# Dot products, normalisations, leaky parts, sums of x and one weight load in other steps at the borders of the aggregations

## The chip, the cores and the metric

One core of one Trainium2 chip runs the kernel. The metric is the time of one execution in device microseconds, lower is better.

## The reference, cut to what matters

Four graph layers over 1,250 nodes of 1,024 features and 21,250 edges (20,000 and one loop for each node), each followed by a residual sum and a layer norm.

```python
x = layernorm(x + L0(x))   # x1 = x @ W1 + b1; four tanh-gated aggregations; concat [x1, gnn_out]
x = layernorm(x + L1(x))   # h = relu(x @ W_self0 + mean(x) @ W_neigh0 + b0)
                           # out = h @ W_self1 + mean(h) @ W_neigh1 + b1
x = layernorm(x + L2(x))   # below
x = layernorm(x + L3(x))   # relu(norm-weighted segment_sum of (x @ W) + b)
...
def L2(x):                 # attention
    h = x @ W
    al, ar = h @ a_l, h @ a_r
    e = exp(-leaky_relu(al[src] + ar[dst], 0.1))
    rowsum = segment_sum(e, src)
    return elu(segment_sum(e[:, None] * h[dst], src) / (rowsum[:, None] + 1e-5))
```

## The kernel before

The nodes are ten tiles of 125. The edges become a matrix of counts of 1,250 x 1,250, so each aggregation (`ag`, numbers 0 to 3) is a matrix product with it, and each layer's product with a weight matrix (`sw`, numbers 0 to 5) is split into seven half-size products by five pairs of tiles, 35 jobs, from sums and differences of quarters of the operands (`node_sums`, `weight_sums`). Every f32 operand is split into a high part, cast by ScalarE, and a low part, subtracted by VectorE, and TensorE multiplies three combinations. The jobs stand in one list, `sw0 sw1 ag0 sw2 sw3 ag1 sw4 ag2 sw5 ag3` behind the gate layers, and an aggregation's jobs go by tile and half, half 1 first. Tables such as `APPLY_AT`, `S_AT`, `DOTS_AT`, `XPOS` and `TILE_EXP` name the job at which an engine does each piece of side work; each engine runs its own instructions in the order of the jobs and waits on semaphores for the others. At job j VectorE does in turn its part of the job, the low parts of later operands (`ahead`), and then side work (`behind`).

Of the kernel before, what the change touches and what calls it, by code (L numbers as in the profile page):

```python
# [9 lines left out]
NT = N // T  # L10
# [71 lines left out]
def schedule():  # L82

    jobs = [Job("x1", n) for n in range(NT)]
    for k in range(4):
        jobs += [Job("gate", d, k) for d in range(NT)]
    for kind, n in ORDER:
        if kind == "sw":
            jobs += [Job("sw", w=n, p=p, t=t) for p in range(NP) for t in range(NH)]
        else:  # L90
            jobs += [Job("ag", d, a=n, f=f) for d in range(NT) for f in (1, 0)]
    return jobs


JOBS = schedule()
NJ = len(JOBS)
J0 = {k: next(j for j, job in enumerate(JOBS) if job.kind == "gate" and job.layer == k) for k in range(4)}
LAST_GATE = J0[3] + NT - 1
SJ = [[[next(j for j, o in enumerate(JOBS) if o.kind == "sw" and (o.w, o.p, o.t) == (w, p, t)) for t in range(NH)]
       for p in range(NP)] for w in range(6)]  # L100
AJ = [[[next(j for j, o in enumerate(JOBS) if o.kind == "ag" and (o.a, o.d, o.f) == (a, d, f)) for f in range(2)]
       for d in range(NT)] for a in range(4)]
# [14 lines left out]
def before(j, us):  # L117

    return max(k for k in range(j) if START[k + 1] <= START[j] - us)
# [70 lines left out]
SLAB_AT, PAIR_LOAD = {}, {}  # L190
for _P in range(6 * NP):
    _w, _p = divmod(_P, NP)
    _before = SJ[_w][0][0] - 1
    if _p == 0 and JOBS[_before].kind != "sw":
        for _k in range(4):
            SLAB_AT.setdefault(_before - 2 + (JOBS[_before].kind == "gate" and _k > 1), []).append(4 * _P + _k)
        for _i in range(2):
            PAIR_LOAD.setdefault(_before - 4, []).append(2 * _P + _i)
        continue
    _w1, _p1 = divmod(_P - 1, NP)  # L200
    for _k in range(4):
        SLAB_AT.setdefault(SJ[_w1][_p1][_k] - 1, []).append(4 * _P + _k)
    if _p == 1 and JOBS[_before].kind != "sw":
        for _i in range(2):
            PAIR_LOAD.setdefault(_before - 1, []).append(2 * _P + _i)
        continue
    _w2, _p2 = divmod(_P - 2, NP)
    for _i in range(2):
        PAIR_LOAD.setdefault(SJ[_w2][_p2][2 + 2 * _i] - 1, []).append(2 * _P + _i)
# [28 lines left out]
XPOS, APPLY_AT = {}, {}  # L238
for _d in range(NT):
    _last = _d == NT - 1  # L240
    XPOS[0, _d] = J0[3] + _d + 3 if _d < 7 else LAST_GATE + 2 * _d - 13
    XPOS[1, _d] = SJ[2][0][1] if _last else AJ[0][_d + 1][1]
    XPOS[2, _d] = SJ[4][0][3] if _last else AJ[1][_d + 1][0]
    XPOS[3, _d] = SJ[5][0][4] if _last else AJ[2][_d + 1][0]
    APPLY_AT.setdefault(SJ[4][0][1] if _last else AJ[1][_d + 1][1], []).append((1, _d))
    APPLY_AT.setdefault(SJ[5][0][2] if _last else AJ[2][_d + 1][1], []).append((2, _d))
    APPLY_AT.setdefault(NJ - 1 if _last else AJ[3][_d + 1][1], []).append((3, _d))
APPLY_AT.setdefault(LAST_GATE, []).append((0, 8))
APPLY_AT.setdefault(LAST_GATE + 2, []).append((0, 9))
S_JOB = [J0[3] + 6, J0[3] + 8, LAST_GATE + 2, LAST_GATE + 4, LAST_GATE + 6,  # L250
         AJ[0][4][0], AJ[0][6][0], AJ[0][8][0], AJ[0][9][0], SJ[2][0][2],
         AJ[1][5][1], AJ[1][7][1], AJ[1][9][1], SJ[4][0][0], SJ[4][0][4],
         AJ[2][5][1], AJ[2][7][1], AJ[2][9][1], SJ[5][0][0], SJ[5][1][0]]
NS = len(S_JOB)
X1_AT, S_AT, S_STORE = {}, {}, {}
for _n, _j in enumerate(S_JOB):
    S_AT.setdefault(_j, []).append(_n)
# [1 line left out]
    if _n % NH >= 3:  # L259
        X1_AT.setdefault(before(_j, 14.0) if _n >= NH else J0[3] + 3 + _n % NH, []).append(_n)  # L260

DOTS_AT = {(SJ[4][0][2] if d == NT - 1 else AJ[1][d + 1][0]): d for d in range(NT)}
ATT_ROW = {d: AJ[1][d + 2][0] if d < NT - 2 else SJ[4][0][2] if d == NT - 2 else SJ[4][1][1] for d in range(NT)}
WC_POS = [SJ[2][2][n] for n in range(4)]
WC_LOAD = {AJ[0][k][1]: k for k in range(8)}
WC_AT = {AJ[0][0][1] + 2 * k + 1 + i: (k, i) for k in range(8) for i in range(2)}

TILE_AT, TILE_LOW, TILE_SUM, TILE_EXP, AR_LOAD = {}, {}, {}, {}, {}
LOW_TILE = [_d % 3 for _d in range(NT)]
for _a in range(4):  # L270
    for _d in range(NT):
        _j = AJ[_a][_d][1]
        if _a == 2:
            TILE_SUM.setdefault(before(_j, 27.0), []).append(_d)
            TILE_EXP.setdefault(before(_j, 19.5), []).append(_d)
        TILE_AT.setdefault(before(_j, 12.0 if _a == 2 else 9.0), []).append((_a, _d))
        TILE_LOW.setdefault(SJ[4][6][2] if (_a, _d) == (2, 0) else before(_j, 12.0 if _a == 2 else 9.0), []).append((_a, _d))
        AR_LOAD.setdefault(before(_j, 28.0 if _a == 2 else 16.0), []).append((_a, _d))
# [71 lines left out]
def places():  # L350
# [6 lines left out]
    def add(at, j, group):  # L357
        at.setdefault(j, []).append(len(groups))
        prev["group", len(groups)] = last.get(group.bank)
        last[group.bank] = ("group", len(groups))  # L360
        groups.append(group)

    for j, job in enumerate(JOBS):
# [11 lines left out]
        for d in range(NT):  # L375
            if ATT_ROW[d] == j:
                add(after, j, Group("att", 5 if job.kind == "ag" else 6 + d % 2, d))
# [42 lines left out]
def gnn_program(nc, xT, x, es, ed, W1, b1, gw, gb, Ws0, Wn0, b0, Ws1, Wn1, bb1, W2, a2, W3, b3, out):  # L420
# [24 lines left out]
    with ctx:  # L445
# [1371 lines left out]
        def vector_program(_):  # L1817
# [294 lines left out]
            def node_sums(n):  # L2112

                I, t, b, w, o = sums_at(n)
                a, x5 = (XT[(NT * I + rows_[t]) % 2][:].rearrange("p k n -> p (k n)") for rows_ in (TOP, BOTTOM))
                q.wait_ge(s_te, TE[X_GROUP[I, BOTTOM[t]]])
                if b:
                    a = w
                    q.wait_ge(d_x1[b], 16 * (I + 1))
                    if I == 0:  # L2120
                        q.wait_ge(s_xo, 4 + 2 * b)
                elif n % NH:
                    stored_sums(q, n - 1)
                elif I:
                    stored_sums(q, n - 3)
                if n in (0, 15):
                    q.wait_ge(d_ts, 16 * (24 if n else 4))
                chain("v", ve.tensor_tensor(o[:, QW:2 * QW], x5[:, 0:QW], x5[:, QW:2 * QW], ALU.add))
                chain("v", ve.tensor_tensor(o[:, 0:QW], a[:, 0:QW], x5[:, 0:QW], ALU.subtract))
                mine()  # L2130
                chain("v", ve.tensor_tensor(w[:, 0:QW], o[:, QW:2 * QW], a[:, 0:QW], ALU.subtract))
                mine()
                ve.tensor_tensor(w[:, QW:2 * QW], a[:, QW:2 * QW], w[:, 0:QW], ALU.subtract).then_inc(s_sum4, 1)

            def weight_sums(m, which):

                b = TB[m // 4 in (1, 2, 3, 4)]
                q.wait_ge(d_tb, 32 * (m + 1))
                for i in which:
                    o, x, y = ((0, 1, 0), (1, 3, 1), (3, 3, 0), (2, 2, 3))[i]  # L2140
                    if i:
                        q.wait_ge(s_tsum, 4 * m + i)
                    ve.tensor_tensor(b[:, o, :], b[:, x, :], b[:, y, :], ALU.subtract).then_inc(s_tsum, 1)
# [5 lines left out]
            def slab_lower(s):  # L2149
                P, k = divmod(s, 4)  # L2150
                h = slab_set(P)
                q.wait_ge(s_sh, s + 1)
                ve.tensor_tensor(SL[h][k][:], WS[k], SH[h][k][:].bitcast(f32), ALU.subtract).then_inc(s_sl, 1)
# [20 lines left out]
            def leak(d):  # L2174
                t = TATT[d]
                q.wait_ge(s_sum, d + 1)
                ve.scalar_tensor_tensor(t, t, 0.1, t, ALU.mult, ALU.max).then_inc(s_leak, 1)

            def att_times(d):
                t, i = TATT[d], ar_index(2, d)  # L2180
                ar_landed(q, i)
                q.wait_ge(s_exp, d + 1)
                ve.scalar_tensor_tensor(t, t, FMAX, Ar[i % 2][:], ALU.min, ALU.mult).then_inc(s_mul, 1)
# [11 lines left out]
            def behind(j):  # L2195

                for s in SLAB_AT.get(j, []):
                    slab_lower(s)
                for m, which in SUM_AT.get(j, []):
                    weight_sums(m, which)  # L2200
                for d in TILE_EXP.get(j, []):
                    att_times(d)
                for d in TILE_SUM.get(j, []):
                    leak(d)
                if JOBS[j].p or JOBS[j].kind == "ag":
                    for n in S_AT.get(j, []):
                        node_sums(n)
                if j in DOTS_AT:
                    dots(DOTS_AT[j])
                if j in WC_AT:  # L2210
                    wc_step(*WC_AT[j])
# [351 lines left out]
```

## Time and profile before

| what | value |
|---|---|
| median of 3 runs | 1486.83 us (1482.96 to 1493.5) |
| profiled execution, its own time | 1483.43 us |
| its span in the profile | 1481.6 us |
| mean granted TensorE clock | 0.992 |
| PE, busy | 1445.4 us (98%) |
| DVE, busy | 1071.0 us (72%) |
| ACT, busy | 803.9 us (54%) |
| POOL, busy | 241.7 us (16%) |
| chain of waits: PE, DVE, ACT, DMA | 75%, 10%, 8%, 3% |

The span is what the profiler shows of one execution; the time of that execution is a little longer. PE is TensorE, DVE is VectorE, ACT is ScalarE, POOL is GpSimd. Busy shares are averages over the whole span. The chain of waits is followed back from the last instruction to what released each one.

### The profile page before, as it was taken

The page shows a single profiled execution, that of the slowest core. Times are in us where ns is not written, and L with a number is a line of the kernel's source. Part 1 is how long each engine was busy: PE and PEld are TensorE (multiplying, and loading weights), DVE is VectorE, ACT ScalarE, POOL GpSimd, SP SyncE. Part 2 cuts the span into 40 slices and gives each one's busy share as a digit, 9 for nine tenths or more (in the row PEclk, how much of TensorE's full clock was granted, in tenths as well). Part 3 has the DMA queues.
Part 4 walks back from the last instruction along what each step waited for, and adds up shares of the span by engine and source line. Part 5 has one row for each costly group of instructions (what it writes and reads, how often), then busy time and mean ns, then how long its engine had stood idle before and what let it go on. Part 6 is the DMA issues. An engine that isn't in the chain of part 4 may idle for free.

```text
span 1481.6 us, 19654 instructions
## 1 busy us (share of the span) xinstructions
PE 1445.4 (98%) x6625; PEld 1160.3 (78%) x6625; DVE 1071.0 (72%) x1765; ACT 803.9 (54%) x1568; POOL 241.7 (16%) x329
## 2 busy tenths in 40 slices
PE   7999999999999999999999999998999999999997
PEld 6887877877877777888787777886777888877776
DVE  9888889887865677556657676788668787566555
ACT  7677776767755355333453553334655666555221
POOL 0110022233410000000100001553002443100011
PEclk9999999999999999999999999998999999999999
DMA  6334175335899988457899783688645655765343
GB/s 201 114 124 157 35 243 177 102 121 179 308 354 346 368 310 274 149 188 249 271 328 356 264 313 114 231 300 301 209 139 161 198 189 214 258 198 164 101 146 91
DMA packets 143762, 316.44 MB, mean 214 GB/s; under 512 B 26474, under 2 KB 53604, under 8 KB 140584
## 3 DMA queue, kind: packets, MB, share of 16 engines
q1 hardware_dynamic: 126366, 255.83, 51.5%
q10 hardware_dynamic: 17290, 59.26, 10.9%
q8 instruction: 60, 0.98, 0.3%
q14 instruction: 46, 0.38, 0.1%
HBM read 205.93 MB, written 109.10 MB: 213 GB/s over the span
## 4 chain that ended last, share of the span: by engine, by line
PE 75%; DVE 10%; ACT 8%; DMA 3%; issue 3%; POOL 1%; ACTq 0%; SPq 0%; DVEq 0%; POOLq 0%
PE bank L1279 12%; PE bank L1280 11%; PE bank L1281 11%; PE bank L1296 11%; PE bank L1307 8%; ACT Tt L1429 4%; PE bank L1300 3%; PE bank L1298 3%; PE bank L1251 3%; PE bank L1248 3%; PE bank L1249 3%; DVE Tt L1852 2%; PE bank L1367 2%; PE bank L1176 2%; DMA us<-xt_d 1%
## 5 line engine op out<-in xcount | busy, mean ns | idle before, releaser
L2147 DVE TENSOR_TENSOR ul<-us,uh 128x500 fp32r<-128x500 f32 x210 | 142.4, 680 | 150.7 <-ACT uh L1574 150.3
L1296 PE MATMUL bank<-Zh,Mh 125*125 125x512 f32 (+1 forms) x610 | 238.9, 393 | 0.0
L1574 ACT CAST uh<-us 128x500 fp32r<-128x500 f32 x210 | 127.9, 611 | 122.0 <-PE bank L1281 55.9
L1279 PE MATMUL bank<-s0h,uh 128*125 128x512 f32 x440 | 176.5, 401 | 6.8 <-DVE ul L2147 5.9
L1280 PE MATMUL bank<-s0l,uh 128*125 128x512 f32 x440 | 175.1, 398 | 0.0
L1281 PE MATMUL bank<-s0h,ul 128*125 128x512 f32 x440 | 174.9, 398 | 0.0
L1279 PE MATMUL bank<-s1h,uh 128*125 128x512 f32 x400 | 159.9, 400 | 4.3 <-DVE R L1941 4.3
L1307 PE MATMUL bank<-Zl,Mh 125*125 125x512 f32 (+1 forms) x410 | 158.6, 389 | 0.0
L1280 PE MATMUL bank<-s1l,uh 128*125 128x512 f32 x400 | 158.4, 396 | 0.0
L1281 PE MATMUL bank<-s1h,ul 128*125 128x512 f32 x400 | 157.9, 395 | 0.0
L1296 PEld LDWEIGHTS bank<-Zh,Mh 125*125 125x125 f32 x610 | 113.1, 185 | 27.0
L1429 ACT ACTIVATE Tt<-PB,Q 125x125 f32<-125x125 f32 x400 | 120.7, 387 | 1.9 <-ACT XO L1454 1.9
L1279 PEld LDWEIGHTS bank<-s0h,uh 128*125 128x125 f32 x440 | 82.8, 188 | 29.8 <-issue 9.1
L1281 PEld LDWEIGHTS bank<-s0h,ul 128*125 128x125 f32 x440 | 82.5, 188 | 21.3
L1280 PEld LDWEIGHTS bank<-s0l,uh 128*125 128x125 f32 x440 | 82.7, 188 | 20.0
L1279 PEld LDWEIGHTS bank<-s1h,uh 128*125 128x125 f32 x400 | 74.9, 187 | 24.0 <-DVE R L1941 5.6
L1307 PEld LDWEIGHTS bank<-Zl,Mh 125*125 125x125 f32 x410 | 76.0, 185 | 18.1
L1281 PEld LDWEIGHTS bank<-s1h,ul 128*125 128x125 f32 x400 | 74.6, 186 | 19.2
L1280 PEld LDWEIGHTS bank<-s1l,uh 128*125 128x125 f32 x400 | 74.8, 187 | 18.0
L1852 DVE TENSOR_TENSOR Tt<-Tt,Ar 125x1250 f32<-125x1250 f32 (+2 forms) x48 | 65.5, 1370 | 31.2 <-ACT Tt L1429 31.0
L1251 PE MATMUL bank<-ZBh,Ml 125*125 125x512 f32 x200 | 79.5, 398 | 1.6 <-DVE Ml L1839 1.4
L2417 POOL TENSOR_TENSOR mv<-mv,half 125x1 f32<-125x1 f32 x39 | 40.5, 1040 | 247.8 <-DVE mv L1899 247.4
(224 smaller groups left out, 3197.2 us busy)
## 6 DMA issues: line engine op xcount, KB each, us to landing
us<-s_d SPq DMA_DIRECT2D x120, 250.0 KB, 4.2
t_d<-TB SPq DMA_DIRECT2D x24, 1024.0 KB, 5.3
WSA<-t_d SPq DMA_DIRECT2D x48, 512.0 KB, 5.2
us<-xt_d SPq DMA_DIRECT2D x90, 250.0 KB, 4.9
Ar<-a_d SPq DMA_DIRECT2D x70, 312.5 KB, 3.1
xt_d<-XT ACTq DMA_DIRECT2D x40, 500.0 KB, 4.7
x_d<-XO ACTq DMA_DIRECT2D x30, 512.0 KB, 3.9
R<-x_d SPq DMA_DIRECT2D x60, 256.0 KB, 3.8
```

Of the source, the lines that this page charges most:

```text
L1248: te.matmul(o, Mh[i][:, s, :], zh, start=(n == 0), stop=False)
L1249: te.matmul(o, Mh[i][:, s, :], zl, start=False, stop=False)
L1251: m = te.matmul(o, Ml[i][:, s, :], zh, start=False, stop=(n == NT - 1))
L1279: te.matmul(o, a, SH[h][k][:], start=(new and k == 0), stop=False, skip_group_check=not new)
L1280: te.matmul(o, a, SL[h][k][:], start=False, stop=False, skip_group_check=not new)
L1281: m = te.matmul(o, b, SH[h][k][:], start=False, stop=(k == 3), skip_group_check=not new)
L1296: te.matmul(o, hi_[:, s, :], zh, start=(s == 0), stop=False)
L1307: m = te.matmul(o, hi_[:, s, :], zl, start=False, stop=(s == NT - 1))
L1429: m = ac.activation(t[:, s, :], PB[:, d, :], ACT.Tanh, bias=PQ[k % 2][1][:, s:s + 1])
L1574: ac.copy(uh[U_RING[u]][:], us[U_RING[u]][:]).then_inc(s_uh, 1)
L1852: ve.tensor_tensor(t[:, blocks, :], t[:, blocks, :], Ar[a % 2][:, blocks, :], ALU.mult).then_inc(s_mul, 1)
L2147: ve.tensor_tensor(ul[U_RING[u]][:], us[U_RING[u]][:], uh[U_RING[u]][:].bitcast(f32), ALU.subtract).then_inc(s_ul, 1)
```

## The change

It edits entries of the tables that say at which job a piece of side work is done. At the end of aggregation 1, tile 8 is normalised (`APPLY_AT`), turned (`XPOS`) and multiplied with the attention vectors (`DOTS_AT`) in later jobs, and tile 9's dot products and the turned row of tiles 8 and 9 (`ATT_ROW`) come later too. In product 5, tile 9 is turned and the last sums of x are formed one job earlier, and one sum of x near the last gate layer is formed a job earlier. The first half of the second set of weights after an aggregation is loaded one job earlier. VectorE's leaky parts and multiplications with the counts for aggregation 2 move one job on where the following job is one of a product. ScalarE's tables `TILE_SUM` and `TILE_EXP` stay as they are. No operation is added or taken away.

```diff
--- before.py
+++ after.py
@@ -202,7 +202,7 @@
         SLAB_AT.setdefault(SJ[_w1][_p1][_k] - 1, []).append(4 * _P + _k)
     if _p == 1 and JOBS[_before].kind != "sw":
         for _i in range(2):
-            PAIR_LOAD.setdefault(_before - 1, []).append(2 * _P + _i)
+            PAIR_LOAD.setdefault(_before - 1 - (JOBS[_before].kind == "ag" and _i == 0), []).append(2 * _P + _i)
         continue
     _w2, _p2 = divmod(_P - 2, NP)
     for _i in range(2):
@@ -240,17 +240,17 @@
     _last = _d == NT - 1
     XPOS[0, _d] = J0[3] + _d + 3 if _d < 7 else LAST_GATE + 2 * _d - 13
     XPOS[1, _d] = SJ[2][0][1] if _last else AJ[0][_d + 1][1]
-    XPOS[2, _d] = SJ[4][0][3] if _last else AJ[1][_d + 1][0]
-    XPOS[3, _d] = SJ[5][0][4] if _last else AJ[2][_d + 1][0]
-    APPLY_AT.setdefault(SJ[4][0][1] if _last else AJ[1][_d + 1][1], []).append((1, _d))
+    XPOS[2, _d] = SJ[4][0][3] if _last else AJ[1][_d + 1][0] if _d < 8 else SJ[4][0][0]
+    XPOS[3, _d] = SJ[5][0][3] if _last else AJ[2][_d + 1][0]
+    APPLY_AT.setdefault(SJ[4][0][1] if _last else AJ[1][_d + 1][1] if _d < 8 else AJ[1][9][0], []).append((1, _d))
     APPLY_AT.setdefault(SJ[5][0][2] if _last else AJ[2][_d + 1][1], []).append((2, _d))
     APPLY_AT.setdefault(NJ - 1 if _last else AJ[3][_d + 1][1], []).append((3, _d))
 APPLY_AT.setdefault(LAST_GATE, []).append((0, 8))
 APPLY_AT.setdefault(LAST_GATE + 2, []).append((0, 9))
-S_JOB = [J0[3] + 6, J0[3] + 8, LAST_GATE + 2, LAST_GATE + 4, LAST_GATE + 6,
+S_JOB = [J0[3] + 6, J0[3] + 8, LAST_GATE + 1, LAST_GATE + 4, LAST_GATE + 6,
          AJ[0][4][0], AJ[0][6][0], AJ[0][8][0], AJ[0][9][0], SJ[2][0][2],
          AJ[1][5][1], AJ[1][7][1], AJ[1][9][1], SJ[4][0][0], SJ[4][0][4],
-         AJ[2][5][1], AJ[2][7][1], AJ[2][9][1], SJ[5][0][0], SJ[5][1][0]]
+         AJ[2][5][1], AJ[2][7][1], AJ[2][9][1], SJ[5][0][0], SJ[5][0][4]]
 NS = len(S_JOB)
 X1_AT, S_AT, S_STORE = {}, {}, {}
 for _n, _j in enumerate(S_JOB):
@@ -259,13 +259,13 @@
     if _n % NH >= 3:
         X1_AT.setdefault(before(_j, 14.0) if _n >= NH else J0[3] + 3 + _n % NH, []).append(_n)
 
-DOTS_AT = {(SJ[4][0][2] if d == NT - 1 else AJ[1][d + 1][0]): d for d in range(NT)}
-ATT_ROW = {d: AJ[1][d + 2][0] if d < NT - 2 else SJ[4][0][2] if d == NT - 2 else SJ[4][1][1] for d in range(NT)}
+DOTS_AT = {(SJ[4][2][2 * (d - 8)] if d >= NT - 2 else AJ[1][d + 1][0]): d for d in range(NT)}
+ATT_ROW = {d: AJ[1][d + 2][0] if d < NT - 2 else SJ[4][d - 6][3 * (9 - d)] for d in range(NT)}
 WC_POS = [SJ[2][2][n] for n in range(4)]
 WC_LOAD = {AJ[0][k][1]: k for k in range(8)}
 WC_AT = {AJ[0][0][1] + 2 * k + 1 + i: (k, i) for k in range(8) for i in range(2)}
 
-TILE_AT, TILE_LOW, TILE_SUM, TILE_EXP, AR_LOAD = {}, {}, {}, {}, {}
+TILE_AT, TILE_LOW, TILE_SUM, TILE_EXP, MUL_AT, AR_LOAD, LEAK_AT = {}, {}, {}, {}, {}, {}, {}
 LOW_TILE = [_d % 3 for _d in range(NT)]
 for _a in range(4):
     for _d in range(NT):
@@ -273,6 +273,8 @@
         if _a == 2:
             TILE_SUM.setdefault(before(_j, 27.0), []).append(_d)
             TILE_EXP.setdefault(before(_j, 19.5), []).append(_d)
+            MUL_AT.setdefault(before(_j, 19.5) + (JOBS[before(_j, 19.5) + 1].kind == "sw"), []).append(_d)
+            LEAK_AT.setdefault(before(_j, 27.0) + (JOBS[before(_j, 27.0) + 1].kind == "sw"), []).append(_d)
         TILE_AT.setdefault(before(_j, 12.0 if _a == 2 else 9.0), []).append((_a, _d))
         TILE_LOW.setdefault(SJ[4][6][2] if (_a, _d) == (2, 0) else before(_j, 12.0 if _a == 2 else 9.0), []).append((_a, _d))
         AR_LOAD.setdefault(before(_j, 28.0 if _a == 2 else 16.0), []).append((_a, _d))
@@ -2198,9 +2200,9 @@
                     slab_lower(s)
                 for m, which in SUM_AT.get(j, []):
                     weight_sums(m, which)
-                for d in TILE_EXP.get(j, []):
+                for d in MUL_AT.get(j, []):
                     att_times(d)
-                for d in TILE_SUM.get(j, []):
+                for d in LEAK_AT.get(j, []):
                     leak(d)
                 if JOBS[j].p or JOBS[j].kind == "ag":
                     for n in S_AT.get(j, []):
```

## Rows read from the trace of the kernel before

**Rows 1.** Busy time by windows; columns: us, PE, PEld, DVE, ACT, POOL, PEclk, DMA.
```profile
1000.00:1020.00 20.00, 17.81 (x80) 14.28 (x79) 16.08 (x25) 7.83 (x15) 7.68 (x9) 0.91 0.72 265
1020.00:1040.00 20.00, 17.13 (x66) 13.21 (x65) 16.69 (x30) 9.66 (x19) 4.42 (x6) 0.83 0.91 335
...
1080.00:1120.00 40.00, 37.01 (x157) 28.69 (x156) 29.59 (x42) 25.08 (x54) 3.02 (x3) 0.99 0.45 122
...
1280.00:1320.00 40.00, 37.32 (x159) 29.28 (x158) 27.31 (x45) 22.82 (x41) 3.87 (x6) 0.96 0.81 290
```

**Rows 2.** Waits of TensorE, 1000 to 1034 us: total, times, longest (us).
```profile
PE bank L1279 <- DVE ul L2147: 2.9, 1, 2.9
PE bank L1367 <- ACT XO L1454: 2.2, 1, 2.2
```

**Rows 3.** Timeline of VectorE, 1010 to 1034 us: start us, us, instruction.
```profile
1021.64 1.23 DVE L2095 CUSTOM_DVE_ANT_0 GSF<-XO,GW 125x1024 bf16<-125x1024 f32 x1
...
1022.91 1.23 DVE L2098 CUSTOM_DVE_ANT_0 GSF<-XO,GW 125x1024 bf16<-125x1024 f32 x1
...
1026.67 0.67 DVE L2147 TENSOR_TENSOR ul<-us,uh 128x500 fp32r<-128x500 f32 x1
```

## The prediction

> TensorE bounds the kernel: it is busy for 1445 of 1481.6 us. The change alters no arithmetic, so it can win only what TensorE loses at the borders: idle time, and time at the lower clock behind it. The costliest border is the one from the second aggregation to the fifth matrix product. From 1000 to 1040 us TensorE idles 2.19 + 2.87 = 5.1 us, and granted clocks of 0.91 and 0.83 cost up to 20 x 0.09 + 20 x 0.17 = 5.2 us more [rows 1].
>
> The two waits there are for the normalised tile 8 (2.2 us) and for a low part of an operand unit (2.9 us) [rows 2]. The change transposes tile 8 one product later, which frees TensorE of the first wait, and normalises it after the casts of the first units, so that their low parts come 1 to 2 us earlier. It moves tile 8's dot products, two VectorE operations of 1.23 us, from ahead of the low part that the second wait is for [rows 3]; that part comes about 2.4 us earlier from this, and more from the earlier start. I expect 1 to 2 us of idle time to stay, since VectorE still does node sums there: 3 to 4 us of idle time and about 3 us of clock are won, 6.5 us.
>
> At the border into the third aggregation TensorE idles 3.0 us [rows 1]; the multiplications with the counts, ahead of a low part that it waits for, come one step later: about 1.5 us won. At the border into the last product it idles 2.7 us and loses up to 40 x 0.04 = 1.6 us of clock [rows 1]; there the slow piece is a transfer that comes after the sums of x, and one transposition and one weight load go out a step earlier: 1 us, uncertain in sign. The early sums of x and the other moves lie off the path: 0.
>
> Sum: 9 us, from 1486.8 to about 1478 us. The strongest way to be slower is that the sums of x, which need tile 8's transposition, now hold VectorE up until TensorE has done it a product later: the low parts behind them come late, and wait and low clock repeat at two borders, near 1493 us.
>
> I predict 1478 us, range 1471 to 1486. Faster by over 1% has a chance of 0.12, within 1% 0.84, slower by over 1% 0.04.

## The result and the profile after

The changed kernel takes 1470.08 us (median of 6 runs, 1467.83 to 1472.22) against 1484.79 us (6 runs) for the kernel before on the same chip: 14.7 us less by the medians. The ratio of the runs is 0.9892, 95% interval 0.9869 to 0.9916, which would be 16 us. The profiled execution took 1468.32 us, with a span of 1466.5 us. TensorE is busy for 1438.5 us of it, 6.9 us less than before with the same 6625 matmuls, and idle for 28.0 instead of 36.2 us. So the 15.1 us between the two spans are 8.2 us of idle time and 6.9 us of faster matmuls.

These are the windows of the kernel after that answer to [rows 1]; the columns are the same.

```profile
1000.00:1020.00 20.00, 17.60 (x74) 13.78 (x73) 19.41 (x31) 7.36 (x13) 9.12 (x14) 0.91 0.82 294
1020.00:1040.00 20.00, 19.66 (x89) 15.34 (x88) 15.49 (x26) 14.23 (x26) 1.00 (x1) 1.00 0.98 353
1080.00:1120.00 40.00, 38.30 (x166) 29.88 (x165) 32.16 (x44) 25.09 (x53) 7.04 (x6) 1.00 0.48 133
1280.00:1320.00 40.00, 39.10 (x169) 30.73 (x168) 25.76 (x41) 24.79 (x45) 0.00 (x0) 1.00 0.72 235
```

Idle time falls from 5.1 to 2.7 us, from 3.0 to 1.7 and from 2.7 to 0.9, and three of the four windows now have the full clock. The later windows hold somewhat later work than in the kernel before, which is 4 to 12 us behind there; the stretches below correct for that. One window that the prediction did not look at changed as well. First the kernel before, then the kernel after:

```profile
700.00:760.00 60.00, 57.75 (x260) 46.41 (x259) 38.37 (x62) 28.29 (x53) 4.39 (x1) 0.97 0.87 297
```
```profile
700.00:760.00 60.00, 60.00 (x278) 48.30 (x276) 42.42 (x67) 31.54 (x58) 4.39 (x1) 1.00 0.90 311
```

TensorE's waits in the kernel before, 700 to 760 us (total, times, longest), are a single one, for the activation (`relu`) of tile 9:

```profile
PE bank L1367 <- ACT Y L1676: 2.3, 1, 2.3
```

ScalarE's timeline of the kernel before shows what that activation stood behind:

```profile
708.43 0.61 ACT L1574 CAST uh<-us 128x500 fp32r<-128x500 f32 x1 [0.36 <-PE bank L1307]
714.86 0.62 ACT L1596 CAST s0h<-WSA 128x512 fp32r<-128x512 f32 x1 [5.82 <-DMA WSA<-in_Ws]
715.38 0.63 ACT L1676 ACTIVATE Y<-Y 125x512 f32<-125x512 f32 x1
```

and the kernel after:

```profile
708.44 0.61 ACT L1576 CAST uh<-us 128x500 fp32r<-128x500 f32 x1 [0.36 <-PE bank L1309]
708.96 0.62 ACT L1598 CAST s0h<-WSA 128x512 fp32r<-128x512 f32 x1
709.97 0.63 ACT L1678 ACTIVATE Y<-Y 125x512 f32<-125x512 f32 x1 [0.39 <-DVE Y L2032]
```

ScalarE runs in order. In the kernel before it stood 5.82 us for weights (`WSA`) with the activation, whose input was ready at about 710 us, behind it. The weights were asked for late, as the timelines of the DMA issues (SPq) show, before and then after:

```profile
698.64 0.42 SPq L845 DMA_DIRECT2D R<-own_d  x1
699.16 0.38 SPq L982 DMA_DIRECT2D XS<-xt_d  x1
707.76 0.32 SPq L955 DMA_DIRECT2D us<-xt_d  x1
708.13 2.42 SPq L973 DMA_DIRECT2D WSA<-in_Ws  x2
```
```profile
701.03 0.38 SPq L975 DMA_DIRECT2D WSA<-in_Ws  x1
701.47 0.46 SPq L847 DMA_DIRECT2D R<-own_d  x1
702.02 1.18 SPq L984 DMA_DIRECT2D XS<-xt_d  x1
707.78 0.32 SPq L957 DMA_DIRECT2D us<-xt_d  x1
708.14 1.09 SPq L975 DMA_DIRECT2D WSA<-in_Ws  x1
```

The load's own buffer was free by then, as its issue at 701.03 us in the kernel after shows; what held it was its place behind a unit load (`us`) at 707.76 us, which waits until VectorE has made an earlier low part. One job earlier it stands in front of that.

**By stretch.** The trace gives the start of each job on TensorE. A is the start of aggregation 0's tile 9 to the ninth job of product 2; B is aggregation 1's tile 8 to the nineteenth job of product 4; C is from there to tile 1 of aggregation 2; D is aggregation 2's tile 9 to the sixteenth job of product 5. In brackets is the time in it that the records of the granted clock put at 1.2 GHz, half of full speed. One profile each, us:

| kernel | median of all its runs | A | B | C | D |
|---|---|---|---|---|---|
| before | 1483.87 to 1485.42 | 37.3 (3.4) | 82.1 (10.2) | 67.3 (3.4) | 62.1 (3.4) |
| after | 1470.08 | 33.3 | 77.1 (3.4) | 64.5 | 58.7 |
| load put back | 1475.93 | 38.1 (3.4) | 77.8 (3.4) | 64.5 | 61.2 (3.4) |
| load early at A alone | 1475.20 | 33.3 | 80.9 (3.4) | 64.5 | 60.4 |
| before + early load | 1479.61 | 33.3 | 81.7 (6.8) | 66.7 | 60.1 |
| tile 8's moves put back | 1474.45 | 33.3 | 82.1 (6.8) | 64.5 | 59.7 |
| before + tile 8's moves | 1480.99 | 37.7 (3.4) | 78.9 (6.8) | 67.3 (3.4) | 62.3 (3.4) |
| dot products put back | 1471.75 | 33.3 | 80.3 (3.4) | 64.5 | 58.5 |
| turn and normalisation put back | 1469.65 | 33.3 | 78.1 (6.8) | 64.5 | 59.0 |
| multiplications and leaky parts put back | 1473.24 | 33.3 | 76.1 | 66.7 | 59.8 |
| multiplications put back | 1471.87 | 33.3 | 76.4 | 68.1 (3.4) | 59.5 |
| leaky parts put back | 1472.20 | 33.3 | 78.2 | 65.4 | 59.2 |
| product 5's moves put back | 1472.81 | 33.3 | 77.7 (3.4) | 64.5 | 60.4 |

A, B, C and D lost 4.0 + 5.0 + 2.8 + 3.4 = 15.2 us, all that the spans differ by. A is 33.3 us in every profile with the early load and C 64.5 us in every one with both of its edits, to 0.1 us; without the early load A is 37.3 to 38.1 us, and with neither edit C is 66.7 or 67.3. B varies from 76.1 to 78.2 and D from 58.2 to 59.8 in the kernels that keep all edits of that stretch, so a difference of 2 us in B or 1.6 us in D between two profiles shows nothing by itself. A stretch without any edit, from the end of product 0 into product 1, took 55.7 to 56.8 us in 14 of the 17 profiles and 58.3, 59.6 and 62.0 in three, so a profile's span alone is no measure of one edit.

### The profile page after: what moved, and what is told of

It reads as the page before. It is cut to its first block, busy times and chain, and to the rows that moved or that the text cites. A ratio compares the mean times of both kernels' runs of the same rounds, so it can differ in the third digit from the quotient of the medians.

```text
span 1466.5 us, 19654 instructions
## 1 busy us (share of the span) xinstructions
PE 1438.5 (98%) x6625; PEld 1154.0 (79%) x6625; DVE 1069.6 (73%) x1765; ACT 803.7 (55%) x1568; POOL 239.9 (16%) x329
## 4 chain that ended last, share of the span: by engine, by line
PE 74%; DVE 11%; ACT 9%; DMA 3%; issue 3%; POOL 0%; ACTq 0%; SPq 0%; DVEq 0%; POOLq 0%
PE bank L1281 12%; PE bank L1282 12%; PE bank L1283 12%; PE bank L1298 11%; PE bank L1309 8%; ACT Tt L1431 4%; PE bank L1302 3%; PE bank L1300 3%; DVE Tt L1854 2%; PE bank L1253 2%; PE bank L1250 2%; PE bank L1251 2%; DMA us<-xt_d 2%; PE bank L1178 2%; PE bank L1369 2%
## 5 line engine op out<-in xcount | busy, mean ns | idle before, releaser
L1250 PE MATMUL bank<-ZBh,Mh 125*125 125x512 f32 x200 | 80.1, 400 | 0.0
```

The lines of the kernel that those rows point to most:

```text
L1250: te.matmul(o, Mh[i][:, s, :], zh, start=(n == 0), stop=False)
```

## The experiments

**1. The load.** The changed kernel, with

```diff
-PAIR_LOAD.setdefault(_before - 1 - (JOBS[_before].kind == "ag" and _i == 0), []).append(2 * _P + _i)
+PAIR_LOAD.setdefault(_before - 1, []).append(2 * _P + _i)
```

> The changed kernel with the weight load put back to its old job at all borders (nothing else). Theory 1 (the load frees ScalarE, which stood 5.8 us for WSA ahead of the relu of tile 9): at the border from aggregation 0 to product 2 the PE wait for Y of 2.3 us and the stretch of low clock at 716 us come back, 3.5 to 4.5 us; at the other borders little, since there the sum is held by other work: 1474 to 1475 us in all. Theory 2 (all gains come from the moved VectorE and ScalarE work, and the border of aggregation 0 got better by chance or by the earlier sum of x): within 1 us of the changed kernel, 1470 us. If the load matters at all three borders alike: 1479 to 1482 us.

1475.93 us, ratio to the kernel before 0.9945 (0.993 to 0.996): 5.9 us above the changed kernel. In TensorE's waits, 700 to 740 us, that for the activation is back, and in ScalarE's timeline the cast stands 6.59 us for the load:

```profile
PE bank L1369 <- ACT Y L1678: 3.0, 1, 3.0
...
716.25 0.62 ACT L1598 CAST s0h<-WSA 128x512 fp32r<-128x512 f32 x1 [6.59 <-DMA WSA<-in_Ws]
```

A takes 4.8 us more and D 2.5; the 0.7 us in B are less than B varies by. Then the load alone, in the kernel before:

> The kernel before with the earlier weight load alone. With the load put back the changed kernel lost 5.9 us, about 4.8 of it at the border from aggregation 0 to product 2 and some 1.5 at product 5. Theory 1 (the load works by itself): about 4 us are won at the first of these borders, and 0 to 1.5 at product 5: 1480 us. Theory 2 (it pays only with the other moves in place): 1484 to 1485 us.

1479.61 us, ratio 0.9964 (0.9951 to 0.9977), 5.4 us won. A falls by the whole 4.0 us without any other edit, and D by 2.0. D's wait of 2.4 us for R stays there, and it is the 3.4 us at 1.2 GHz beside it that are gone. Next, the changed kernel with the load early at A alone:

> The changed kernel with the earlier weight load at the border from aggregation 0 to product 2 alone. Theory 1 (that border is 4 us of the load's worth, product 5 has the other 1 to 2): that border takes 33.3 us as in the changed kernel, product 5's 60 to 61 us instead of 58.7, 1471.5 to 1472.5 us in all. Theory 2 (what product 5 lost with the load put back was chance): 58.7 us there, 1470 us in all.

```diff
-... _before - 1 - (JOBS[_before].kind == "ag" and _i == 0), ...
+... _before - 1 - (JOBS[_before].kind == "ag" and _i == 0 and _w == 2), ...
```

1475.20 us, ratio 0.994 (0.9919 to 0.996). A keeps its 33.3 us. D takes 1.7 us more, 0.6 above all kernels that keep D's edits, so the load is likely part of D's gain. B took 80.9 us, more than expected. There ScalarE's waits, 1000 to 1040 us, name the same load:

```profile
ACT s1h L1598 <- DMA WSA<-in_W: 4.9, 1, 4.9
```

The same wait was 3.3 us in the kernel of the first experiment, whose B was only 0.7 us above; the changed kernel has none. What the load is worth in B is therefore open between about 0 and 4 us. For the same reason the two medians, 1475.20 and 1475.93 us, do not show the 4.8 us that the early load saves at A; A itself does, and so does the load alone in the kernel before.

> The changed kernel with the second half of that weight load a job earlier too. Theory 1 (only the half that went behind a unit load waiting for VectorE was late; the casts of the second half come a job later and find it landed): no change, 1470 us. Theory 2 (the second half still delays the casts after the border): 1 to 2 us won, 1468 to 1469 us.

```diff
-PAIR_LOAD.setdefault(_before - 1 - (JOBS[_before].kind == "ag" and _i == 0), []).append(2 * _P + _i)
+PAIR_LOAD.setdefault(_before - 1 - (JOBS[_before].kind == "ag"), []).append(2 * _P + _i)
```

1470.14 us, ratio 0.9897 (0.9877 to 0.9917): no difference. The first half was the late one.

**2. Tile 8.** The changed kernel with the old lines for `XPOS[2, _d]`, `APPLY_AT` of (1, 8), `DOTS_AT` and `ATT_ROW`:

> The changed kernel with tile 8's normalisation, its transposition, the dot products of tiles 8 and 9 and the turned attention rows put back; the early load, product 5 and the multiplications stay changed. Theory 1 (these moves are the gain at the border from aggregation 1 to product 4): that border loses 4.5 to 6 us again, most of it as low clock at 1027 us, all else stays: 1475 to 1476 us. Theory 2 (the early load made that border's gain): 1470 to 1471 us.

1474.45 us, ratio 0.9935 (0.9917 to 0.9953), 4.4 us lost, and B is at 82.1 us again. TensorE's waits of this kernel, 1000 to 1040 us, beside [rows 2]:

```profile
PE bank L1281 <- DVE ul L2149: 3.5, 2, 2.9
PE bank L1369 <- ACT XO L1456: 1.5, 1, 1.5
```

> The kernel before with tile 8's moves alone (normalisation, transposition, dot products of tiles 8 and 9, turned rows), the term that was sized at 6.5 us. Put back into the kernel as it was, the changed kernel lost 4.4 us in time and its border 5.0 us. Theory 1 (the term is worth about 5 us by itself): 1480 us, the border from aggregation 1 to product 4 down from 82.1 to 77 us. Theory 2 (part of it needs the early load, whose transfer stood in the same queue): 1482 to 1483 us, the border near 79 us.

The same edits alone in the kernel before: 1480.99 us, ratio 0.9975 (0.9964 to 0.9986), 3.3 us won and B at 78.9 us. In time that is between the theories, in B it is as theory 2 had it: 3.2 us of B without the early load, 5.0 us with it. The difference is within what B varies by. The two halves of the edit, each put back alone in the changed kernel, first the dot products (with the old `ATT_ROW`):

```diff
-DOTS_AT = {(SJ[4][2][2 * (d - 8)] if d >= NT - 2 else AJ[1][d + 1][0]): d for d in range(NT)}
+DOTS_AT = {(SJ[4][0][2] if d == NT - 1 else AJ[1][d + 1][0]): d for d in range(NT)}
```

> The changed kernel with the dot products of tiles 8 and 9 and the turned attention rows put back; tile 8 stays normalised and turned later. Theory 1, as predicted (the dot products, 2.4 us, stood ahead of the low part that TensorE waited for, and with them comes the low clock): 3.5 to 5 us of the 4.4 come back, 1474 to 1475 us. Theory 2 (the later normalisation frees ScalarE's casts and with them VectorE, and this is the gain): 1470 to 1471 us.

1471.75 us, ratio 0.9902 (0.9883 to 0.992). B takes 3.2 us more, 2.1 above all kernels that keep its edits, though the median rose by 1.7 only. TensorE's wait for the low part behind these dot products was 1.6 us, against 0.3 in the changed kernel and 2.9 with all of tile 8's moves put back. Then the transposition and the normalisation:

```diff
-XPOS[2, _d] = SJ[4][0][3] if _last else AJ[1][_d + 1][0] if _d < 8 else SJ[4][0][0]
+XPOS[2, _d] = SJ[4][0][3] if _last else AJ[1][_d + 1][0]
-... AJ[1][_d + 1][1] if _d < 8 else AJ[1][9][0], []).append((1, _d))
+... AJ[1][_d + 1][1], []).append((1, _d))
```

> The changed kernel with tile 8 normalised and turned at its old jobs; the dot products stay late. Theory 1 (the dot products carry the border): the wait for XO of 1.5 to 2.2 us comes back, but the one for the low part does not: 0 to 2 us lost, 1470 to 1472 us. Theory 2 (the normalisation carries it): 1474 us.

1469.65 us, ratio 0.9887 (0.9867 to 0.9906). The wait for XO of 2.2 us is back as expected, but B takes only 1.0 us more, which is within its spread: in the changed kernel TensorE waits 2.4 us for the low parts in place of it. So the later turn moved a wait from one place to another, and of the two halves only the dot products show a cost in B. The halves cost 1.7 and -0.4 us of time, together less than the 4.4 us of both; what the two do together beyond their sum stays open. What is left in the changed kernel is one wait of 2.4 us (TensorE's waits, 1000 to 1040 us, in answer to [rows 2]):

```profile
PE bank L1281 <- DVE ul L2149: 2.7, 2, 2.4
```

VectorE's timeline and GpSimd's show what stood ahead of these low parts. These rows answer to [rows 3]: tile 7's dot products stand there ahead of the first low parts, and tile 8's no longer ahead of the one at 1020.28 us.

```profile
1003.41 1.22 DVE L2097 CUSTOM_DVE_ANT_0 GSF<-XO,GW 125x1024 bf16<-125x1024 f32 x1
...
1004.66 2.19 DVE L2100 CUSTOM_DVE_ANT_0 GSF<-XO,GW 125x1024 bf16<-125x1024 f32 x1
...
1008.99 2.34 DVE L2149 TENSOR_TENSOR ul<-us,uh 128x500 fp32r<-128x500 f32 x2
...
1020.28 0.67 DVE L2149 TENSOR_TENSOR ul<-us,uh 128x500 fp32r<-128x500 f32 x1
```
```profile
1004.16 1.61 POOL L2464 TENSOR_TENSOR R<-R,B 125x512 f32<-125x512 f32 x1 [4.96 <-DMA R<-x_d]
...
1009.05 1.74 POOL L2464 TENSOR_TENSOR R<-R,B 125x512 f32<-125x512 f32 x1
```

> The changed kernel with tile 7's two dot products one job later too, and its turned attention row three jobs later in product 4. TensorE idles 2.7 us ahead of product 4 for two low parts that start at 1008.99 us, behind tile 7's dot products (1.23 and 2.19 us). Theory 1 (VectorE's queue holds the border still): the first low parts come 3 us earlier, 1 to 2.5 us of idle time and the low clock of 1010 us (1.7 us) go away: 1467 us. Theory 2 (the same 2.4 us then stand ahead of the third and fourth low parts): 1470 us or slightly above.

1471.13 us, ratio 0.9912 (0.9891 to 0.9932), B at 77.1 us again: the first low parts came at 1006.6 us, but the wait turned up later as one of 3.2 us, behind the dot products in their new place. Theory 2 holds. With the earlier second half of the load on top:

> Both of the last two edits together. Theory 1 (they are independent): the sum of the two, 1466 to 1470 us. Theory 2 (the earlier second half collides with the loads that the earlier border brings): above the run with tile 7's dot products alone.

1471.44 us, ratio 0.9915 (0.989 to 0.9939), B at 79.9 us in its one profile: neither edit adds anything.

**3. The end of product 4.** The changed kernel with both old tables on VectorE:

```diff
-for d in MUL_AT.get(j, []):
+for d in TILE_EXP.get(j, []):
     att_times(d)
-for d in LEAK_AT.get(j, []):
+for d in TILE_SUM.get(j, []):
     leak(d)
```

> The changed kernel with the multiplications with the counts and the leaky parts of aggregation 2 put back to their old jobs. Theory 1 (they held the low parts of the units at the end of product 4): the PE wait of 2.0 us near 1116 us and the low clock after it come back, 2.5 to 3 us: 1473 us. Theory 2 (that wait went away because the earlier borders shifted transfers): 1470 us.

1473.24 us, ratio 0.9929 (0.991 to 0.9948); C takes 66.7 us and the wait of 2.0 us for the low part is back. One at a time:

> The changed kernel with the leaky parts of aggregation 2 alone put back; the multiplications stay late. With both put back the stretch from product 4 into aggregation 2 took 66.7 us, against 64.5 with both late. In the kernel before, VectorE stands idle 1.55 us at 1097 us ahead of a leaky part that waits for ScalarE's sums. Theory 1 (VectorE standing in the leaky part is the cost): the stretch goes back to 66 to 67 us, 1472 us in all. Theory 2, as predicted (the 1.45 us multiplication ahead of the low part is the cost): 64.5 us, 1470 us.

> The changed kernel with the multiplications with the counts alone put back; the leaky parts stay late. Theory 1 (the leaky part is the cost): the stretch from product 4 into aggregation 2 stays at 64.5 us, 1470 us in all. Theory 2, as predicted (the multiplication is the cost): 66 to 67 us, 1472 us.

With the leaky parts back 1472.20 us (0.992, 0.9903 to 0.9936) and C at 65.4 us; with the multiplications back 1471.87 us (0.9922, 0.9906 to 0.9939) and C at 68.1 us, 1.7 us of that being half of 3.4 us at 1.2 GHz. The medians do not tell the two apart, but TensorE's waits do, 1080 to 1125 us. With the leaky parts back the wait of 2.0 us for the low part returns (first row, the longest of two, 2.1 us); with the multiplications back it does not, and TensorE waits for the low part of the next tile of counts instead (second row) and 1.1 us for a cast:

```profile
PE bank L1281 <- DVE ul L2149: 2.9, 2, 2.1
```
```profile
PE bank L1302 <- DVE Ml L2163: 1.4, 1, 1.4
```

VectorE's timeline of the kernel before shows the same. The low part that TensorE took at 1118.5 us, after its wait of 2.0 us, stood behind a leaky part (L2177) that waited for ScalarE's sums; the multiplication (L2183) had run at 1104.05 us:

```profile
1104.05 1.45 DVE L2183 SCALAR_TENSOR_TENSOR TE<-TE,Ar 125x1250 f32<-125x1250 f32 x1
...
1115.68 1.46 DVE L2177 SCALAR_TENSOR_TENSOR TE<-TE 125x1250 f32<-125x1250 f32 x1 [2.15 <-ACT TE L1699]
1117.06 0.68 DVE L1947 TENSOR_TENSOR TT<-bank,TT 125x512 f32<-125x512 f32 x1
1117.66 0.67 DVE L2147 TENSOR_TENSOR ul<-us,uh 128x500 fp32r<-128x500 f32 x1
```

With the leaky parts back VectorE stands for them again, 1085 to 1110 us; the kernel with the multiplications back has no such row:

```profile
DVE TE L2179 <- ACT TE L1701: 3.7, 2, 2.2
```

**4. Product 5.** The changed kernel with `XPOS[3, 9]` at `SJ[5][0][4]` and the last sum of x at `SJ[5][1][0]`:

> The changed kernel with tile 9's transposition and the last sum of x in product 5 put back. Theory 1 (the sums come late, so the store and the load of the next units come late, a chain through a transfer of 9 us): the PE wait for R of 2.4 us near 1300 us and the low clock after it come back, 3 to 4 us: 1473.5 us. Theory 2 (the early load of the weights made that gain): 1470 to 1471 us.

1472.81 us, ratio 0.992 (0.99 to 0.994). TensorE's wait for R, 1270 to 1310 us, is 2.4 us (first row), as the longest in the kernel before; the second row is the kernel after's, the third is from the kernel with the load put back.

```profile
PE bank L1281 <- DVE R L1943: 2.4, 1, 2.4
```
```profile
PE bank L1281 <- DVE R L1943: 0.9, 1, 0.9
```
```profile
PE bank L1281 <- DVE R L1943: 1.9, 1, 1.9
```

So these moves removed the wait of 2.4 us: with the load alone in the kernel before it stayed at 2.4 us. D takes 1.7 us more with these moves back and 2.5 with the load back, 0.6 and 1.4 above its spread: both theories hold a part.

**5. The third sum of x.**

> The changed kernel with the third sum of x (at the border from the gate layers to product 0) put back by one job. The two profiles differ there by no more than 1 us that comes and goes (idle 1.7 + 1.0 us before, 1.8 + 0.6 after). Theory 1: no difference, 1470 us. Theory 2 (it holds the units of product 0): 1471 to 1472 us.

With `LAST_GATE + 2` again 1470.48 us, ratio 0.9902 (0.9883 to 0.9921): no difference.

## Why the prediction was wrong

The forecast was 1478 us, 9 us won, in a range from 1471 to 1486, and faster by over 1% had a chance of 0.12. The kernel took 1470.08 us, a ratio of 0.9892. The forecast counted from 1486.8 us, the median of the first three runs; six runs gave 1484.79 us, so 14.7 us were won and nearly 6 were missing from the sum. The direction and the frame were right: TensorE bounds the kernel, and only its idle time and its slow clock at the borders could be won. The main cause of the outcome is that VectorE's and ScalarE's side work and one weight load no longer stand ahead of what TensorE waits for at four borders; these gave 4.0, 5.0, 2.8 and 3.4 us, where three borders with 6.5, 1.5 and 1 us had been forecast.

- **The border from aggregation 0 to product 2 was left out (0 forecast, 4.0 us measured).** This is the main step that failed. The sum took the early weight load as a small thing in product 5 and did not look at the other borders at which the same edit acts. TensorE waited there 2.3 us for the activation of tile 9, and 3.4 us at 1.2 GHz followed it. ScalarE had stood 5.82 us for the weights just ahead of that activation. With the load alone in the kernel before, this stretch fell from 37.3 to 33.3 us and the kernel by 5.4 us; with the load alone put back it rose to 38.1 us, and the kernel took 1475.93 us. Even without a theory, the listing of TensorE's waits had this one, of 2.3 us, as large as those that the sum was built on.
- **The border from aggregation 1 to product 4 (6.5 us forecast, 5.0 measured).** The mechanism was right, the term too large. Counted from the start of aggregation 1's tile 8, the first low parts came 1.2 us earlier (1 to 2 forecast) and the one behind tile 8's dot products 2.6 us (2.4 forecast), and TensorE's wait for that one fell from 2.9 to 0.3 us. With tile 8's moves put back the stretch took 82.1 us as in the kernel before, and the kernel 1474.45 us. The dot products put back alone cost 3.2 us of the stretch; the turn and normalisation cost 1.0, which is less than the 2 us that the stretch varies by. The claim that the later turn frees TensorE of its first wait held only in name: a wait of 2.4 us for the first low parts took its place, so idle time fell by 2.3 us and not by 3 to 4. Alone in the kernel before, the same edits won 3.3 us in all.
- **The end of product 4 (1.5 forecast, 2.8 measured).** The mechanism was wrong. The sum said that the multiplications with the counts stood ahead of the low part that TensorE waited 2.0 us for, and put the leaky parts among the moves off the path, at 0. It was a leaky part that stood there: VectorE waited 2.15 us in it for ScalarE's sums. With the leaky parts put back alone the wait came back at 2.1 us and the kernel took 1472.20 us; with the multiplications put back alone it did not come back. These cost something else, a wait of 1.4 us for the low part of the next tile of counts, right behind one of them, and 3.4 us at 1.2 GHz, and the kernel took 1471.87 us. Missed was also the low clock after the wait in the kernel before, 3.4 us at half speed, some 1.7 us; it began at 1118.9 us, and the window of rows that the sum was read from ended at 1120.
- **Product 5 (1 us forecast, 3.4 measured).** The sign was left uncertain; it was a clear gain. With the earlier transposition and sum put back the stretch took 1.7 us more and TensorE's wait of 2.4 us for VectorE was back (ScalarE's longest wait for a unit load ahead of it is 4.1 us before and 2.6 after); with the load late it took 1.7 to 2.5 us more, and the load alone in the kernel before took the 3.4 us of low clock away and not the wait. The stretch varies by 1.6 us, so these shares are rough.
- **The clock (about 3 us in the first term and part of the 1 us of product 5, 6.9 measured).** TensorE's busy time fell by 6.9 us with the same matmuls. In the four stretches 20.4 us ran at 1.2 GHz before and 3.4 us after, which by half is 8.5 us less (an estimate, too high where the low level lay in a wait); the end of the kernel gave a little back (4.3 us at that level before, 5.8 after).
- **The early sum of x: right at 0.** With it put back the kernel took 1470.48 us.
- **The rival** (VectorE held up by the sums that need tile 8's later turn, 1493 us) did not come: the low part behind these sums started at 1020.28 us, and TensorE waited under 0.4 us for it.

Open is how much the load gives at the border from aggregation 1 to product 4. ScalarE waits 3.3 to 4.9 us for it when it is late there, but the stretch took 77.8 us in one such kernel and 80.9 us in another, against 76.1 to 78.2 us with all edits. With the load early at the first border alone the kernel took 1475.20 us, hardly less than the 1475.93 us with it late everywhere, though the first border kept its whole gain. The stretches rest on one profile of each kernel.

## What to carry to other kernels

List every place at which a table's edit acts, and hold that list against all of TensorE's waits, however short, not against the largest window alone. Where engines and the queue that issues transfers run in order, the question is what an item stands behind: a load whose buffer is free can be late because it follows one that waits, and the work behind its user is late with it. Price each wait of 2 to 4 us at a border of a kernel that is bound by TensorE with its clock: each such wait that had 3.4 us at half speed beside it cost some 1.7 us more, and one that had 6.8 us some 3.4 us (estimates, by half). And read which operation stands directly ahead of the one that TensorE waited for: at the end of product 4 it was a leaky part that itself waited for ScalarE, and not the multiplication that had run 11 us before.

## What the runs showed of the hardware

The granted clock fell to 1.2 GHz for 3.4 us (once or twice in a row) beside an idle time of TensorE of only about 2 to 4 us, but not every time. At the border from aggregation 0 to product 2 all three kernels with the late load had it, after waits of 2.3 to 3.0 us, and none of the others did. At the end of product 4 the wait of 2.0 us had it in the kernel before and did not with the multiplications and leaky parts put back. In product 5 a wait of 2.4 us had it in two kernels and did not in two others. The shortest wait with it was 1.9 us, and one of 3.0 us, with the leaky parts put back, had none.

Two of VectorE's operations took nearly twice as long where they overlapped with GpSimd's sum: a dot product 2.19 us instead of 1.23, with GpSimd's sum of 1.61 us from 1004.16 us, and a pair of low parts 2.34 us instead of 1.27, with one of 1.74 us from 1009.05 us. The Trainium skill says in "SBUF — State Buffer", under "Who interferes with whom", that a VectorE instruction with two inputs in SBUF contends with a GpSimd instruction that reads SBUF; by that rule, the trace agrees. In the kernel before, a dot product that started at 1005.70 us, just ahead of GpSimd's sum at 1005.74 us, took its usual 1.22 us, and the sum took 2.33 us. Each of the two slow cases took about 1 us more of VectorE, ahead of the low parts or in them, at the border where TensorE still waits; no run shows what that costs TensorE.
